# Dealing anew the evictions, buffers and loads that prepare per-sample matrices in a grouped-convolution kernel

## What was changed

Sets 2 to 6 are evicted by ACT (banks 0 and 1) and VectorE (banks 2 and 3) together; before, VectorE took sets 2 and 4 whole and ACT all others. The PSUM half of a set is now its number's parity, but for set 1. The homes are dealt in another order, and two are added in `rows[0]`, which lies in `diff2` and has been read to the end once set 7 is made; sets 14 and 15 go there. The first convolution waits for set 12 in half A and for set 13 in B_HALF, before for 13 and 12. The second taps are loaded after the stores of sets 0 to 7, and GpSimd prepares them once the first pair's differences are made. The loads of the second pair's x go from ACT's queue to SyncE's, behind the store of set 8 and ahead of those of sets 9 to 13. ACT issues the loads of the first pair's matrices after its third copy of the first convolution, before ahead of the first, and the waits for stores are spread over the copies.

```diff
@@ -80,13 +80,13 @@
         weighted = [early[:, 2 + m].rearrange("p (k o) -> p k o", k=EXPERTS) for m in range(2)]
         centre_taps = [mixw[v][:].rearrange("p b g o -> p (b g o)")[:, 0:BANK].rearrange("p (s c) -> p s c", s=PH)
                        for v in range(2)]
-        homes = [shared[0][:, 0], shared[0][:, 1], shared[1][:, 0], shared[1][:, 1],
-                 staging[:, 0], staging[:, 1], early[:, 0:2].rearrange("p n c -> p (n c)"),
-                 early[:, 2:4].rearrange("p n c -> p (n c)")]
+        homes = [shared[1][:, 0], shared[1][:, 1], early[:, 0:2].rearrange("p n c -> p (n c)"),
+                 early[:, 2:4].rearrange("p n c -> p (n c)"), staging[:, 0], staging[:, 1],
+                 shared[0][:, 0], shared[0][:, 1], rows[0][:, 0:PH * BANK], rows[0][:, PH * BANK:]]
         homes = [h if len(h.shape) == 3 else h.rearrange("p (r c) -> p r c", r=PH) for h in homes]
         AHEAD = 14
-        home_of = [j % len(homes) for j in range(AHEAD)] + [4, 5]
-        LAST_IN_SHARED, LAST_IN_Y = ((8, 9), (10, 11)), ((6, 7), (14, 15))
+        home_of = list(range(len(homes))) + [0, 1, 4, 5, 8, 9]
+        LAST_IN_SHARED, LAST_IN_Y, LAST_IN_DIFF = ((6, 7), (10, 11)), ((2, 3), (12, 13)), (14, 15)
         ATT_BANK = ((A, 0), (B_HALF, 3))
 
         wide_at = [0]
@@ -145,13 +145,15 @@
         MIX_LOADS = 16 * PH
 
         def half_of(j):
-            return A if j < 2 else 1 - j % 2 if j < AHEAD else j % 2
-
-        BY_DVE = (2, 4)
+            return A if j == 1 else j % 2
+
+        HALVED = (2, 3, 4, 5, 6)
 
         def taken(j):
-            who = "dve" if j in BY_DVE else "act"
-            return agg_taken[who], sum((k in BY_DVE) == (j in BY_DVE) for k in range(j + 1))
+            return agg_taken["act"], j + 1
+
+        def upper_taken(j):
+            return agg_taken["dve"], HALVED.index(j) + 1
 
         def same_home_before(j):
             return max(k for k in range(j) if home_of[k] == home_of[j])
@@ -220,14 +222,22 @@
             load_taps(0)
             load_x_on(sp, 0)
             load_rows(1)
-            load_taps(1)
             def store_agg(j):
                 m, part = divmod(j, SETS)
                 sp.wait_ge(*taken(j))
+                if j in HALVED:
+                    sp.wait_ge(*upper_taken(j))
                 sp.dma_start(columns_of(m, part), homes[home_of[j]]).then_inc(agg_stored[j], 16)
 
-            for j in range(AHEAD):
+            for j in range(SETS):
                 store_agg(j)
+            load_taps(1)
+            store_agg(SETS)
+            sp.wait_ge(diff_ready[0], PRODUCTS)
+            load_x_on(sp, 1)
+            for j in range(SETS + 1, AHEAD):
+                store_agg(j)
+
             def step(i):
                 if whole(i) and i == 0:
                     for j in range(AHEAD, 2 * SETS):
@@ -284,6 +294,8 @@
                 middle = centre_taps[v]
                 w = prod_w[v]
                 pool.wait_ge(taps_loaded[v], 16 * 3)
+                if v == 1:
+                    pool.wait_ge(diff_ready[0], PRODUCTS)
                 for s in range(PH):
                     centre = middle[:, s, CG * s:CG * (s + 1)]
                     pool.tensor_tensor(centre, centre, small_eye, ALU.add)
@@ -359,12 +371,16 @@
             aggregate(0, 1, half_of(1))
             finish_bias(0)
             finish_bias(1)
+            pe.wait_ge(*taken(1))
+            aggregate(0, 2, half_of(2))
             pe.wait_ge(bias_ready, 2)
-            aggregate(0, 2, half_of(2))
-            for j in range(3, AHEAD):
+            aggregate(0, 3, half_of(3))
+            for j in range(4, AHEAD):
                 if j == SETS:
                     pe.wait_ge(rows_loaded[1], 16 * 2)
                 pe.wait_ge(*taken(j - 2))
+                if j - 2 in HALVED:
+                    pe.wait_ge(*upper_taken(j - 2))
                 aggregate(j // SETS, j % SETS, half_of(j))
 
             def conv_tile(v, kind, half, s, g, cols, start=False, stop=False):
@@ -481,7 +497,7 @@
 
             def front(i):
                 if whole(i) and i == 0:
-                    conv(0, 0, taken(AHEAD - 1), taken(AHEAD - 2), (1, 2, 4), nothing)
+                    conv(0, 0, taken(AHEAD - 2), taken(AHEAD - 1), (1, 2, 4), nothing)
                 else:
                     conv(0, i, (x2_ready, PB * (i - 1) + 1), (x2_ready, PB * (i - 1) + 2),
                          (PRODUCTS * i + (1 if whole(i) and i == 1 else 3),
@@ -573,41 +589,43 @@
                 act.wait_ge(agg_pe, j + 1)
                 if j >= len(homes):
                     act.wait_ge(agg_stored[same_home_before(j)], 16)
-                nc.scalar.copy(homes[home_of[j]], psum[:, half_of(j), :, :]).then_inc(agg_taken["act"], 1)
+                rows_here = slice(0, PH // 2 if j in HALVED else PH)
+                nc.scalar.copy(homes[home_of[j]][:, rows_here], psum[:, half_of(j), rows_here, :]
+                               ).then_inc(agg_taken["act"], 1)
 
             for j in range(AHEAD):
-                if j not in BY_DVE:
-                    take_agg(j)
-                if j == AHEAD - 1:
-                    act.wait_ge(diff_ready[0], PRODUCTS)
-                    load_x_on(act, 1)
-
-            act.wait_ge(taps_ready, 1)
-            for j in range(SETS):
-                act.wait_ge(agg_stored[j], 16)
-            load_mix_on(act, 0, 0)
-
-            def all_stored(sets):
-                for j in sets:
+                take_agg(j)
+
+            def first_matrices():
+                act.wait_ge(taps_ready, 1)
+                for j in range(SETS):
                     act.wait_ge(agg_stored[j], 16)
-
-            def take_sums(v, n, halves=(A, B_HALF), home=None):
+                load_mix_on(act, 0, 0)
+
+            def nothing():
+                pass
+
+            def take_sums(v, n, halves=(A, B_HALF), home=None, behind_signed=nothing):
                 A, B_HALF = halves
                 home = v if home is None else home
                 done = CONV_SIGNALS * n
                 if not (whole(n) and n == 0):
                     act.wait_ge(y_ready[v], 2 * n)
                 else:
-                    all_stored(LAST_IN_SHARED[v])
+                    act.wait_ge(agg_stored[LAST_IN_SHARED[v][0]], 16)
                 act.wait_ge(conv_done[v], done + 2)
                 nc.scalar.copy(shared[v][:, 0], psum[:, A, :, :]).then_inc(shared_ready[v], 1)
                 into = y[home][:].rearrange("p j g b m -> p j g (b m)")
+                if whole(n) and n == 0:
+                    act.wait_ge(agg_stored[LAST_IN_SHARED[v][1]], 16)
                 act.wait_ge(conv_done[v], done + 3)
                 nc.scalar.copy(shared[v][:, 1, 0:2], psum[:, B_HALF, 0:2, :]).then_inc(shared_ready[v], 1)
                 act.wait_ge(conv_done[v], done + 4)
                 nc.scalar.copy(shared[v][:, 1, 2:4], psum[:, B_HALF, 2:4, :]).then_inc(shared_ready[v], 1)
+                behind_signed()
                 if whole(n) and n == 0:
-                    all_stored(LAST_IN_Y[v])
+                    for j in LAST_IN_Y[v]:
+                        act.wait_ge(agg_stored[j], 16)
                 act.wait_ge(conv_done[v], done + 5)
                 nc.scalar.copy(into[:, 0, 0:2], psum[:, A, 0:2, :]).then_inc(sums_taken[v], 1)
                 act.wait_ge(conv_done[v], done + 6)
@@ -636,7 +654,9 @@
                 act.wait_ge(bias_ready, 2)
                 nc.scalar.copy(bias_now[:], bias_table[:, bass.ds(PB * i, (LEAD + 1) * PB), :]).then_inc(picked, 1)
                 act.wait_ge(picked, i + 1)
-                if has_front(i):
+                if whole(i) and i == 0:
+                    take_sums(0, 0, behind_signed=first_matrices)
+                elif has_front(i):
                     take_sums(0, i)
                 if whole(i) and i == 0:
                     for j in range(AHEAD, 2 * SETS):
@@ -684,6 +704,9 @@
 
             def diff_of_x2(n, kinds):
                 dve.wait_ge(x2_ready, PB * (n + 1))
+                if whole(n) and n == 0:
+                    for j in LAST_IN_DIFF:
+                        dve.wait_ge(agg_stored[j], 16)
                 size = PH * T - 1
                 at = [x2[:, start:start + size] for start in (HALF - 1, 0, HALF, 1)]
                 make_diffs(1, at, kinds, lambda kind: diff_of(1, kind)[:, 0:size])
@@ -733,9 +756,10 @@
                 dve.wait_ge(bias_pe, m + 1)
                 nc.vector.tensor_copy(bias_table[:, LEAD * PB:LEAD * PB + B, m], psum[:, B_HALF, 2 * m, 0:B]
                                       ).then_inc(bias_ready, 1)
-            for j in BY_DVE:
+            for j in HALVED:
                 dve.wait_ge(agg_pe, j + 1)
-                nc.vector.tensor_copy(homes[home_of[j]], psum[:, half_of(j), :, :]).then_inc(agg_taken["dve"], 1)
+                nc.vector.tensor_copy(homes[home_of[j]][:, PH // 2:PH], psum[:, half_of(j), PH // 2:PH, :]
+                                      ).then_inc(agg_taken["dve"], 1)
```

## The computation

```python
def L0_and_L2(x, c, weight, c_weight, bias):      # x: (128, 128, 2048), all float32
    out = lax.conv_general_dilated(x, weight, window_strides=(1,), padding=[(4, 4)],
              dimension_numbers=('NCH', 'OIH', 'NCH'), feature_group_count=4)   # 9 taps
    return out + jnp.einsum('nd,od->no', c, c_weight)[:, :, None] + bias[None, :, None]

def L1_and_L3(x, embedding, W0, b0, W1, b1, W2, b2, weight, bias_k):            # 8 experts
    h = jax.nn.gelu(embedding @ W0 + b0, approximate=False)
    h = jax.nn.gelu(h @ W1 + b1, approximate=False)
    att = jax.nn.softmax(h @ W2 + b2, axis=-1)
    agg_w = jnp.einsum('bk,koi->boi', att, weight[..., 0])
    return jnp.einsum('boi,bih->boh', agg_w, x) + (att @ bias_k)[:, :, None]

x = x + L0(x, cond_128, ...)
x = x + L1(x, cond_128, ...)
x = x + L2(x, cond_128, ...)
x = x + L3(x, cond_128, ...)
```

## Where the time went without the edit

| | |
|---|---|
| measured time, median of 3 runs | 2497.8 us (2497.75 to 2498.95) |
| profiled execution | 2493.67 us, span 2491.9 us |
| PE (TensorE matmul) busy | 2460.8 us, 99% of the span |
| VectorE busy | 2136.1 us, 86% |
| ACT (ScalarE) busy | 1523.4 us, 61% |
| GpSimd busy | 32.0 us, 1% |
| DMA, mean over the span | 143 GB/s |
| DMA, first fortieth of the span | 361 GB/s |
| mean granted TensorE clock | 0.997 of full speed |

### One profiled run, no edit

How to read it: one execution, slowest core, us unless ns; L and a number is a source line. 1 busy time by engine, 2 the same in 40 slices (tenths; PEclk the granted TensorE clock), 3 DMA queues, 4 the chain that set the end, 5 groups by cost and what they waited for, 6 DMA issues and landing times.

```text
span 2491.9 us, 99092 instructions
## 1 busy us (share of the span) xinstructions
PE 2460.8 (99%) x45256; PEld 1402.0 (56%) x45256; DVE 2136.1 (86%) x796; ACT 1523.4 (61%) x1116; POOL 32.0 (1%) x28
## 2 busy tenths in 40 slices
PE   7999999999999999999999999999999999999998
PEld 3444444444555555555666666666666666666664
DVE  6988988889889889889889888898898898898883
ACT  5566666666666666666666666666666666666665
POOL 5000000000000000000000000000000000000000
PEclk9999999999999999999999999999999999999999
DMA  9444444444444444444444454444444444444433
GB/s 361 149 145 150 126 132 159 130 126 157 138 126 145 149 126 137 152 132 126 150 145 126 137 157 128 127 159 135 126 150 144 126 142 150 129 128 154 139 95 120
DMA packets 186682, 357.23 MB, mean 143 GB/s; under 512 B 12754, under 2 KB 143834, under 8 KB 154010
## 3 DMA queue, kind: packets, MB, share of 16 engines
q1 hardware_dynamic: 184824, 352.50, 45.2%
q10 hardware_dynamic: 1826, 4.23, 0.5%
HBM read 205.69 MB, written 150.99 MB: 143 GB/s over the span
## 4 chain that ended last, share of the span: by engine, by line
PE 97%; DMA 1%; ACT 1%; DVE 1%; issue 0%; SPq 0%; ACTq 0%
PE psum L373 61%; PE psum L441 35%; DMA mix_dram<-y 1%; DMA out<-outb 0%; ACT y L576 0%; DVE h L730 0%; PE psum L300 0%; ACT outb L625 0%; DVE y L727 0%; PE psum L347 0%; DVE diff L695 0%; DVE shared L738 0%; DVE y L738 0%; DVE y L750 0%; ACT y L612 0%
## 5 line engine op out<-in xcount | busy, mean ns | idle before, releaser
L373 PE MATMUL psum<-diff,prod_w 32*64 32x512 f32 x28672 | 1684.0, 588 | 8.0 <-ACT y L576 2.5
L373 PEld LDWEIGHTS psum<-diff,prod_w 32*64 32x64 f32 x28672 | 908.1, 131 | 684.4 <-issue 401.9
L695 DVE TENSOR_TENSOR diff<-xin 128x2052 f32<-128x2052 f32 x256 | 994.0, 3929 | 288.4 <-PE psum L373 288.4
L441 PE MATMUL psum<-y,mixw 32*64 32x512 f32 x16384 | 1020.1, 588 | 5.5 <-ACT y L576 3.4
L441 PEld LDWEIGHTS psum<-y,mixw 32*64 32x64 f32 x16384 | 545.8, 131 | 371.2 <-issue 221.1
L695 DVE TENSOR_TENSOR diff<-x 128x2055 f32<-128x2055 f32 x256 | 571.2, 2299 | 4.7 <-ACT x L664 4.7
L625 ACT ACTIVATE outb<-psum,bias_now 128x2048 f32<-128x2048 f32 x129 | 252.2, 1956 | 197.9 <-PE psum L441 196.3
L664 ACT ACTIVATE x<-psum,bias_now 128x2048 f32<-128x2048 f32 x128 | 252.8, 1975 | 195.4 <-PE psum L441 195.4
L603 ACT COPY shared<-psum 128x2048 f32<-128x2048 f32 x128 | 239.1, 1868 | 170.4 <-PE psum L373 169.5
L748 DVE TENSOR_TENSOR y<-y,shared 128x2048 f32<-128x2048 f32 x128 | 293.1, 2290 | 38.2 <-ACT y L614 38.2
L616 ACT COPY y<-psum 128x2048 f32<-128x2048 f32 x128 | 239.2, 1869 | 93.6 <-PE psum L373 93.6
(11 more groups left out here) (61 smaller groups left out, 83.3 us busy)
## 6 DMA issues: line engine op xcount, KB each, us to landing
out<-outb SPq DMA_DIRECT2D x127, 1024.0 KB, 4.8
xin<-x SPq DMA_DIRECT2D x126, 1024.0 KB, 6.8
mixw<-mix_dram SPq DMA_DIRECT2D x508, 128.0 KB, 5.5
mix_dram<-shared SPq DMA_DIRECT2D x8, 1024.0 KB, 12.5
mix_dram<-y SPq DMA_DIRECT2D x8, 1024.0 KB, 12.0
xin<-x ACTq DMA_DIRECT2D x2, 1024.0 KB, 10.9
y<-experts ACTq DMA_DIRECT2D x2, 512.0 KB, 4.6
prod_w<-conv_w SPq DMA_DIRECT2D x4, 256.0 KB, 7.9
```

The costliest lines, as they stand in the source:

```text
L373: return pe.matmul(psum[cols, half, g, :], prod_w[v][at, kind, s, cols], moving, start=start, stop=stop, skip_group_check=True)
L441: mm = pe.matmul(psum[cols, half, r, :], mixw[home][at, b, g, cols], y[home][at, :, g, b, :], start=g == 0, stop=g == GROUPS - 1)
L695: nc.vector.tensor_tensor(into(kind), in0, in1, op).then_inc(diff_ready[v], 1)
```

## Measured

New time over old: 0.9965, so close to no change.

The changed kernel took 2486.01 us (median of 6 executions, 2485.12 to 2488.92), the kernel before on the same occasions 2497.51 us (6 executions, 2491.83 to 2498.95). The ratio is 0.9965 with a 95% interval of 0.9955 to 0.9975: 0.35% less, which of 2497.5 us is 8.7 us, with 6.2 to 11.2 in the interval. The size is less sure than the sign: the executions of before scatter (three at 2497.75 to 2498.95, three at 2491.83 to 2497.26), so that the two medians lie 11.5 us apart, and 50 later executions of before, taken beside the experiments, have medians of 2494.35 and 2493.43, 8.3 and 7.4 us above the 2486.01 of after. The profiled executions stand closer together, at 2488.92 us (span 2487.1), the slowest of the six, against 2493.67 (span 2491.9). What sets single executions apart is told with the first experiment.

What follows compares the result with a forecast made beforehand. TensorE was taken to bound the kernel from the first mix; earlier convolution (-5.1 us), no pause (2.23) and no store wait, against 4.05 us of issues, start it 7.3 us earlier: 2490.8 us, 8 in 10 within 2488.0 to 2495.5.

Steps and rivals of the forecast that it cites:

- the gain lies ahead of the first mix: Before the first mix: any gain is the time by which it starts earlier, 7.3 us; the stretches behind only shift.
- The first convolution near 37.6 us instead of 42.73: Matrix sets, first term: split sets at 1.25 us each and waiting for set 12 start the convolution 5.1 us earlier.
- The 2.23 us pause in the convolution: Middle of the first convolution, second term: the 2.23 us wait behind ACT goes; second half resumes near 46, not 53.50.
- The sum's last term: Before the first mix: no store wait, 4.05 us of load issues between ACT's copies; mix near 59 instead of 66.34.
- its strongest objection: Matrix loads before the mix: still 13.3 us to land, mix at 65.7, 2498 us, no gain; within 0.2% had 0.24.
- the last two sets go to an idle buffer: Sets 14 and 15: an idle buffer removes their wait for a store that landed at 64.25 us, 19.84 after issue.

Runs made afterwards that it cites:

- the first experiment: The kernel before, unchanged, run again for a second trace; its traced execution took 2492.09 us, against 2493.67 in the first trace.

## Review

### Why the prediction came out right in its total, and where its steps missed

**The main cause.** The change gains because the first mix starts earlier, and it needs two parts at once for that. Before, the mix, which started at 66.34 us, waited for two things that ended within 0.8 us: the eviction of set 14 into a buffer whose store landed at 64.25 us (out at 66.2), and the landing of the first pair's matrices near 65.4. With another, idle buffer given to sets 14 and 15 and nothing else changed, the kernel took 0.9995 of the time before, and the mix started at 66.31 us behind matrices that landed at 66.22, 1.1 us earlier than in a trace of before with the same early clock. With all of the change but that buffer it took 1.0005, and the mix started at 67.34 behind a store that landed at 65.25. With all of the change it took 0.9965, and the mix started at 60.79. So the buffer is needed for all of the gain and by itself makes at most the 1.1 us, which the times do not show. The other half is that the matrices land earlier, at 60.70 us. Two parts of the change bear on this, each by about 2 us of the mix's start: with the split taken out the mix started at 62.89 us (time 0.9978 of before), and with the second pair's x put back on ACT's queue at 62.52 (0.9982). Of the latter's 1.7 us, 1.27 is that the matrices were issued later. The times of these two kernels alone would not settle it, as their intervals touch that of the change. Their two costs need not add up, and the rest (the issues moved behind the third copy, the taps loaded later) was not tried by itself.

**That the gain lies ahead of the first mix, and the rest only shifts.** Right. The mix started 5.55 us earlier in the trace, a convolution of the dense part 5.59, and TensorE was busy all of the time from 120 to 2360 us in both. The one exception, 0.85 us lost near 2380 us in the trace of the changed kernel, comes and goes by 0.82 us between two traces of the kernel before as well.

**The first convolution near 37.6 us instead of 42.73, by the split and by waiting for set 12.** Right: 39.13 us in a trace that was 1.89 us behind by the first set's product (11.55 us before, 13.44 after), mostly by a half-clock stretch from 9 to 13 us, and 37.11 in one without that stretch. Two split sets took 2.57 us (22.00 to 24.57), 1.28 each, for the estimate of 1.25. (Its own figures, 28 us and five evictions of 1.85 us up to set 12, give 37.3 and not 37.6.) What the prediction did not see is that this term is worth little by itself. With the split alone the convolution started at 40.20, and at 53.46 it resumed where it had resumed before (53.50), behind a copy whose buffer had to be stored first, with the DMA engines at 385 GB/s.

**The 2.23 us pause in the convolution goes.** Right: it ran through in 13.01 us.

**The sum's last term: set 14 out at 58 us, VectorE's second sum at 59, and the mix then.** This step failed: the sum left out the landing of the matrices, which ended last. VectorE's sum was done at 57.36 us, earlier even with the lost 1.89 us, as the four issues on ACT took 1.85 us and not the 4.05 of the sum. But the mix waited until 60.70 for the matrices, 3.3 us more. The prediction named this as its strongest objection, with 65.7 us, and set it aside because those loads had stood behind 2 MB of x on their own queue. That was half the reason: with x out of the way the last load still took 11.79 us, where it had taken 15.6 before. (The 13.3 us it used is the median of the four loads, and 52 + 13.3 is 65.3 and not 65.7.) The two errors nearly cancelled. That the predicted 7.3 us lies inside the measured 6.2 to 11.2 us is therefore in part luck: the mix started when it did for another reason than the one in the sum.

**That the last two sets go to an idle buffer.** Not quite: in the changed kernel that buffer held sets 8 and 9 first, and set 15 waited 2.04 us for the store of set 9, until 57.86 us. The matrices landed later still, at 60.70, so this cost nothing.

**Why the matrices are slow.** The two queues share the DMA engines packet by packet. DMA queues of after from 54 to 58 us, packets and MB (q10 is ACT's, q1 is SyncE's):

```profile
q1 hardware_dynamic: 635, 1.27, 81.4%
q10 hardware_dynamic: 636, 0.31, 25.9%
```

ACT's queue got as many packets as SyncE's, 636 against 635, but its rows are 512 bytes and the stores' 2 KB, so it got a fifth of the bytes. The first of these packets moved near 51 us, 3.5 us after the first issue. The 512 KB are about 1,000 of them, and at 636 in 4 us that takes some 6.5 us more, an estimate from these two counts. With four stores held back the same queue made 368 packets in the one microsecond from 55 us, where it made 166 beside the stores, and the matrices landed 2.2 us earlier. The Trainium skill, "DMA: Bandwidth & Descriptors", section "Queues, rings and completion order", says that each DMA engine "round-robins between the queue rows it has work for, at *packet* granularity". The trace's equal counts agree with that. In the kernel with only the idle buffer the same queue moved x first; its DMA queues from 54 to 58 us:

```profile
q10 hardware_dynamic: 225, 1.04, 70.2%
q1 hardware_dynamic: 234, 0.45, 28.8%
```

Again the packets are level, 225 to 234, now with x's larger packets taking most of the bytes. x delayed the matrices there, as the prediction had it: the last load took 15.57 us to land, against 11.79 in the changed kernel. The stores beside them did the rest. How much x costs hangs on how far ahead it is issued: put back on that queue some 4 us ahead of the matrices in the changed kernel, it made that 12.25 us.

**The absolute time.** The forecast of 2490.8 us was made from a base of 2497.8, from which its 7.3 us give 2490.5; by the ratio it comes out at 2489.1, inside the range of 2488.0 to 2495.5, while the median of the executions, 2486.0, lies below it. The kernel before itself ran from 2490.6 to 2499.0 us over all its executions.

### What to carry to other kernels

When a wait is to be removed, look for the one that ends just behind it: the profile names the last releaser alone, and here a second, unnamed one ended within 0.8 us of it, so that removing the first moved the stage by 1.1 us at most and the time by nothing that could be measured. Where the DMA engines are saturated, work that is made ready sooner can merely queue sooner, as the split did alone; what counts is which transfer the next stage needs, what stands ahead of it on its queue, and the size of its rows against those beside it. Holding other traffic back for its sake has to be paid: here it brought a stage forward by 2.2 us, cost 3.37 us at the stage that needed the held transfers and left the kernel 4.4 us behind.

### What the runs showed of the hardware that was not expected

- Two busy queues shared the DMA engines by packets and not by bytes: 635 and 636 packets in 4 us, 1.27 and 0.31 MB.
- Four issues of 128 KB on ACT's queue took 3.49 to 4.05 us in the four traces where 2 MB had been issued on it just before, and 1.85, 1.86, 1.86 and 2.30 us in the four where nothing had been issued on it since the first microseconds. With x issued at 43.56 and the matrices at 48.77, 5.2 us apart, they took 1.95. Why is not shown.
- Executions of one kernel differ by single stretches at the lower of TensorE's two clock levels (1.2 instead of 2.4 GHz). With one near 10 us, where TensorE had been waiting in short pieces, four matrix products took 3.01 us in one trace of the kernel before and 1.98 in the other; with one in the tail, behind a pause of 1.89 us that ends at 2458 us, the rest took 1.7 us longer (57.15 against 55.46 us from the same output to the end). The two traces are of one kernel, so neither stretch belongs to a kernel, and a single pair of profiles differed by 4.8 us where the ratio gives 8.7.
